# Second attention: rows joined three sequences ahead, one ring for input and residual rows, output bias by TensorE, a new order of a round

### What does this kernel compute?

```python
x = x + attn_a(layernorm(x)); x = x + ffn(layernorm(x))
# attention b, S = 512, D = 512, chunks of 128
q = h @ Wq + bq;  k = h @ Wk + bk;  v = h @ Wv + bv;  gate = sigmoid(h @ Wg + bg)
local = softmax(causal(q_c k_c^T / sqrt(D))) @ v_c      # within a chunk
cross_i = q_i @ state;  state = state + k_i^T v_i       # over earlier chunks
x = x + ((local + cross) * gate) @ Wo + bo              # h = layernorm(x)
x = x + ffn(layernorm(x))   # sigmoid router, 2 of 4 groups, 4 of 16 experts, relu^2 experts, a shared expert
```

### What does the change do?

The rows of a sequence live in one ring of five tiles from their load to their store (`xr`): the join, the layernorm, the addition of Y and the store all act on the same tile, and the copy `xres` is gone. The output bias is split into bf16 parts, laid on three rows, and added by two matmuls with `ones` into Y ahead of the output products. Rows are joined for sequence s+3 instead of s+2, behind `lowered`. On VectorE the statistics come ahead of `lowered`, and `groups` and `choose` (the routing) go between the gate products. On ScalarE the logarithm and exponential, with their table loads, move ahead of the copies of P. On TensorE R0, R1 move behind g1 and L behind V1. GpSimd gathers from T to U1 and scatters from g1 to V3.

```diff
-    ORDER = ("T", "M", "D", "O0", "O1", "X", "y0", "y1", "P", "g0", "U0", "U1", "g1", "g2", "V0", "V1", "V2", "V3",
-             "R0", "R1", "L", "g3", "W")
+    ORDER = ("T", "M", "D", "O0", "O1", "X", "y0", "y1", "P", "g0", "U0", "U1", "g1", "R0", "R1", "g2", "V0", "V1", "L",
+             "V2", "V3", "g3", "W")
     BANKS = {"T": ("F0", "F1"), "M": ("P0",), "D": ("D0",), "O0": ("P0",), "O1": ("P1",), "X": ("D1",), "y0": ("F0",),
-             "y1": ("F1",), "P": ("D1",), "g0": ("F0",), "U0": ("P0",), "U1": ("P1",), "g1": ("F1",), "g2": ("F0",),
-             "V0": ("D0",), "V1": ("D1",), "V2": ("P0",), "V3": ("P1",), "R0": ("F1",), "R1": ("F0",), "L": ("F1",),
+             "y1": ("F1",), "P": ("D1",), "g0": ("F0",), "U0": ("P0",), "U1": ("P1",), "g1": ("F1",), "R0": ("F0",),
+             "R1": ("F1",), "g2": ("F0",), "V0": ("D0",), "V1": ("D1",), "L": ("F1",), "V2": ("P0",), "V3": ("P1",),
              "g3": ("F0",), "W": ("Y0", "Y1")}
-    ACT_EMPTIES = ("D", "O0", "O1", "y0", "y1", "P", "g0", "g1", "g2", "R0", "R1", "L", "g3")
+    ACT_EMPTIES = ("D", "O0", "O1", "y0", "y1", "P", "g0", "g1", "R0", "R1", "g2", "L", "g3")
...
-    GATHER_AT = ("U0", "U1", "g1", "g2", "V0", "V1", "V2", "V3")
-    SCATTER_AT, LATE_AT = ("R1", "L", "g3"), ("T", "D", "O1", "y1", "P")
+    GATHER_AT = ("T", "D", "O1", "y0", "y1", "g0", "U0", "U1")
+    SCATTER_AT = ("g1", "R1", "g2", "V0", "V1", "L", "V2", "V3")
     LAST_AT = ("O1", "U1", "V1", "V3")
     TWO_AT = ("T", "D", "O0", "O1", "X", "y0", "y1", "P", "g0", "U0", "U1", "g1", "g2", "V0", "V1", "V2")
-    RES_AT = "g0"
...
     RAW = 2
-    NXR = 3
+    RING = 5
...
-        bqk, bo = sb("bqk", [P, 2, DT]), sb("bo", [P, H])
-        xin, xres = shared_c.xin, sb("xres", [P, NXR, TB, H])
+        bqk, bo, bo_parts = sb("bqk", [P, 2, DT]), sb("bo", [P, H]), sb("bo_parts", [P, 2 * H], BF16)
+        ring = sb("ring", [P, RING - 2, TB, H])
...
+        def xr(s):
+
+            return shared_c.xin[:, s % RING] if s % RING < 2 else ring[:, s % RING - 2]
...
-                    if ahead and s >= 0:
-                        at_least(sp, ln_done, s + 1)
-                        at_least(sp, res_ready, s + 1)
-                        at_least(sp, x_loaded, 16 * s)
-                        sp.dma_start(xin[:, s % 2], seq_rows(sp, base_d, s + 2)).then_inc(x_loaded, 16)
+                    if 2 <= s + 3 < nseq:
+                        at_least(sp, r_done, s + 4 - RING)
+                        at_least(sp, x_stored, 16 * (s + 4 - RING))
+                        at_least(sp, x_loaded, 16 * (s + 1))
+                        sp.dma_start(xr(s + 3), seq_rows(sp, base_d, s + 3)).then_inc(x_loaded, 16)
...
-                        sp.dma_start(seq_rows(sp, x_out, s - 1), xres[:, (s - 1) % NXR]).then_inc(x_stored, 16)
+                        sp.dma_start(seq_rows(sp, x_out, s - 1), xr(s - 1)).then_inc(x_stored, 16)
...
-                        pool.wait_ge(packed, 3 * (s // BATCH) + (1, 2, 3, 3)[s % BATCH])
...
-                    held, mine = SCATTERS.get(s - 1, ()), SCATTERS.get(s, ())
+                    mine = SCATTERS.get(s, ())
                     for name in ORDER:
-                        if len(held) == 1 and s < nseq and name in LATE_AT:
-                            i = len(SCATTER_AT) + LATE_AT.index(name)
-                            pool.wait_ge(f_done, PASSED[s, name])
-                            scatter(held[0], i // 2, PAIR_OF[i % 2])
                         if 2 <= s + 3 < nseq and name in GATHER_AT:
                             i = GATHER_AT.index(name)
                             at_least(pool, f_done, PASSED[s, name])
                             gather(s + 3, i // 2, PAIR_OF[i % 2])
-                        if name == RES_AT and front:
-                            at_least(pool, c_step, PICKS * (s + 1))
-                            at_least(pool, x_stored, 16 * (s - 1))
-                            at_least(pool, r_done, s - 1)
-                            nc.gpsimd.tensor_tensor(xres[:, (s + 1) % NXR], xin[:, (s + 1) % 2],
-                                                    bo[:].unsqueeze(1).to_broadcast([P, TB, H]),
-                                                    ALU.add).then_inc(res_ready, 1)
...
+                    if ahead or route:
+                        nc.scalar.preload_act_table_set("natural_log_exp_and_others")
...
+                    if ahead or route:
+                        act.wait_ge(dev_var, s + 3)
+                        nc.scalar.activation(lnv[:], var[:], ACT.Ln).then_inc(dev_log, 1)
+                        act.wait_ge(dev_log, s + 3)
+                        nc.scalar.activation(guess[:], lnv[:], ACT.Exp, scale=-0.5).then_inc(dev_guess, 1)
+                        nc.scalar.preload_act_table_set("exp_and_others")
...
                         summed(s, 0)
-                        summed(s, 1)
-                    if front:
-                        gated(n, 1)
-                        gated(n, 2)
-                    if ahead or route:
-                        nc.scalar.preload_act_table_set("natural_log_exp_and_others")
-                        act.wait_ge(dev_var, s + 3)
-                        nc.scalar.activation(lnv[:], var[:], ACT.Ln).then_inc(dev_log, 1)
-                        act.wait_ge(dev_log, s + 3)
-                        nc.scalar.activation(guess[:], lnv[:], ACT.Exp, scale=-0.5).then_inc(dev_guess, 1)
-                        nc.scalar.preload_act_table_set("exp_and_others")
+                    if route:
                         act.wait_ge(dev_ready, s + 3)
-                    if route:
                         if p:
                             act.wait_ge(n_stored, 16 * p)
                             act.wait_ge(f_done, filled(p - 1, "R1"))
                         for b in range(TB):
-                            ins = nc.scalar.activation(rxn[:, b, :], xres[:, p % NXR, b, :], ACT.Identity,
+                            ins = nc.scalar.activation(rxn[:, b, :], xr(p)[:, b, :], ACT.Identity,
                                                        scale=rstd[:, 0, b:b + 1], bias=shift[:, 0, b:b + 1])
                         ins.then_inc(r_done, 1)
-                    if ahead:
-                        if s >= 0:
-                            act.wait_ge(f_done, filled(s, "U1"))
-                        for b in range(TB):
-                            ins = nc.scalar.activation(xn[:, a % 2, b, 0:H - 1], xin[:, a % 2, b, 0:H - 1], ACT.Identity,
-                                                       scale=rstd[:, 1, b:b + 1], bias=shift[:, 1, b:b + 1])
-                        ins.then_inc(ln_done, 1)
+                    if core:
+                        summed(s, 1)
+                    if front:
+                        gated(n, 1)
                     if route:
                         for k in range(KT):
                             act.wait_ge(f_done, filled(p, "R%d" % k))
                             nc.scalar.copy(yT[:, k], bank("R%d" % k)).then_inc(f_act, 1)
+                    if front:
+                        gated(n, 2)
+                    if ahead:
+                        act.wait_ge(dev_ready, s + 3)
+                        if s >= 0:
+                            act.wait_ge(f_done, filled(s, "U1"))
+                        for b in range(TB):
+                            ins = nc.scalar.activation(xn[:, a % 2, b, 0:H - 1], xr(a)[:, b, 0:H - 1], ACT.Identity,
+                                                       scale=rstd[:, 1, b:b + 1], bias=shift[:, 1, b:b + 1])
+                        ins.then_inc(ln_done, 1)
+                    if route:
...
+                    x = xr(s)[:, b, :]
                     for k in range(TOP_K):
                         j = s * PICKS + b * TOP_K + k
                         if k:
                             dve.wait_ge(c_step, j - PICKS)
-                        nc.vector.scalar_tensor_tensor(out=xin[:, s % 2, b, :], in0=yg[:, b, k, :],
-                                                       scalar=routes1.wall[:, j:j + 1], in1=xin[:, s % 2, b, :],
+                        nc.vector.scalar_tensor_tensor(out=x, in0=yg[:, b, k, :],
+                                                       scalar=routes1.wall[:, j:j + 1], in1=x,
                                                        op0=ALU.mult, op1=ALU.add).then_inc(c_step, 1)
...
                         jumps(n)
                         pack(BATCH * n, 1)
                     if i == 1:
-                        pack(BATCH * n + 1, 1)
+                        pack(BATCH * n + 1, 2)
                     if i == 2:
-                        pack(BATCH * n + 2, 2)
+                        pack(BATCH * n + 3, 1)
                     if i == 3:
                         table(n)
 
+                def bias_parts():
+                    one, two = bo_parts[:, 0:H], bo_parts[:, H:2 * H]
+                    own, rest, sum3 = staged[:, 0, :], staged[:, 1, :], staged[:, 2, :]
```

(114 more changed lines are left out.)

### What did one profiled run look like?

One profiled execution on the slowest core, in us unless ns is written; L12 is line 12 of the kernel. 1 busy time (PEld: TensorE's weight loads), 2 busy tenths in 40 slices (PEclk: granted clock), 3 DMA queues, 4 the chain that ended last, 5 costly groups with the idle time before them and its releaser, 6 DMA issues. The chain is left out here.

```text
span 2987.1 us, 56255 instructions
## 1 busy us (share of the span) xinstructions
PE 2581.7 (86%) x16640; PEld 1997.8 (67%) x16656; DVE 2088.0 (70%) x5061; ACT 1484.9 (50%) x3045; POOL 1399.3 (47%) x1605
## 2 busy tenths in 40 slices
PE   6899899999999868889899689888888649999983
PEld 4565566556566546778799577776667548888872
DVE  7887777878778467776556557877787644666754
ACT  3444454445454424555577554444444337666651
POOL 1333332333323317345664164477775635654556
PEclk9999999999999978999999899999999869999996
DMA  4112111112111146666898532244443359888884
GB/s 159 51 51 90 56 51 52 58 52 93 52 51 51 44 166 212 201 204 217 276 325 296 163 107 88 89 148 149 145 145 122 140 207 309 288 300 305 299 271 145
DMA packets 209468, 465.21 MB, mean 156 GB/s; under 512 B 27908, under 2 KB 120196, under 8 KB 208132
## 3 DMA queue, kind: packets, MB, share of 16 engines
q1 hardware_dynamic: 160004, 327.12, 32.1%
q0 software_dynamic: 49152, 134.28, 13.6%
HBM read 217.50 MB, written 243.27 MB: 154 GB/s over the span
## 5 line engine op out<-in xcount | busy, mean ns | idle before, releaser
L381 POOL TENSOR_SCALAR_AFFINE_SELECT a_pt<-a_pt 128x512 f32<-128x512 f32 (+1 forms) x320 | 178.0, 556 | 670.3 <-ACT a_pt L481 669.7
L481 ACT ACTIVATE a_pt<-a_S 128x384 f32<-128x384 f32 (+3 forms) x640 | 254.6, 452 | 267.0 <-PE a_S L779 263.7
L1059 POOL DMA_INDIRECT slots<-f_xn,k_picks x256 | 261.6, 1022 | 243.6 <-PE f_Z L1567 92.7
L2664 POOL DMA_INDIRECT f_yg<-made,k_picks x256 | 254.1, 992 | 171.8 <-PE f_Z L2857 99.2
L629 DVE TENSOR_REDUCE a_mx<-a_FB 128x2 f32<-128x384 f32 (+4 forms) x512 | 276.2, 591 | 27.5 <-PE a_FB L754 14.5
L1835 POOL DMA_INDIRECT k_yg<-made,k_picks x224 | 215.3, 961 | 150.0 <-DVE k_xin L2007 59.8
L751 PE MATMUL a_FB<-a_kb,a_qb 128*128 128x192 bf16 (+4 forms) x1008 | 201.7, 265 | 59.2 <-DVE a_mx L629 51.9
L792 PE MATMUL a_PV<-a_pt,a_vv 128*32 128x192 f32 (+4 forms) x2048 | 198.2, 371 | 2.7 <-POOL a_pt L388 2.6
L1849 POOL DMA_INDIRECT slots<-b_staged,k_picks x160 | 159.4, 996 | 73.3 <-issue 40.2
L751 PEld LDWEIGHTS a_FB<-a_kb,a_qb 128*128 128x128 bf16 x1024 | 102.0, 100 | 136.3 <-DVE a_mx L629 88.6
L779 PE MATMUL a_S<-a_qs,a_ks 97*128 97x384 f32 (+3 forms) x640 | 178.4, 361 | 16.2 <-issue 15.9
(11 more groups left out here) (402 smaller groups left out, 6815.4 us busy)
## 6 DMA issues: line engine op xcount, KB each, us to landing
f_xg<-slots SPq DMA_DIRECT2D x164, 512.0 KB, 6.2
made<-f_ye SPq DMA_DIRECT2D x164, 512.0 KB, 3.9
slots<-a_zeros SPq DMA_DIRECT2D x16, 2560.0 KB, 9.2
a_xin<-in_x SPq DMA_DIRECT2D x16, 512.0 KB, 10.0
x_after_a<-a_xres SPq DMA_DIRECT2D x16, 512.0 KB, 2.9
f_wexp<-in_w_exp SPq DMA_DIRECT2D x8, 1024.0 KB, 11.5
k_xin<-bases SPq DMA_DIRECT2D x16, 512.0 KB, 5.2
x_after_b<-b_xres SPq DMA_DIRECT2D x16, 512.0 KB, 2.9
```

The source lines that it names most:

```text
L381: ins = nc.gpsimd.affine_select(out=v[:, :, 0:P], in_=v[:, :, 0:P], compare_op=ALU.is_ge, fill=0.0, base=0, pattern=[[0, nh], [1, P]], cha ...
L481: nc.scalar.activation(pt[:, u % 4, b * w:(b + 1) * w], S[:, s_bank[2 * u + b], 0:w], ACT.Exp).then_inc(e_done, 1)
L1059: nc.gpsimd.indirect_dma_start(out=slots[GROUP1[s]][:, :], out_offset=bass.IndirectOffsetOnAxis(ap=picks[:, i:i + 1], axis=0), in_=xn[:, s ...
L2664: nc.gpsimd.indirect_dma_start(out=yg[:, b, k, :], out_offset=None, in_=made[s // BATCH][:, :], in_offset=bass.IndirectOffsetOnAxis(ap=pic ...
```

### What were the times without the change?

| | |
|---|---|
| median of 3 runs | 2982.19 us |
| lowest, highest | 2977.14, 2992.47 us |
| the profiled execution | 2988.83 us |
| span of its profile | 2987.1 us |
| TensorE matmuls busy | 2581.7 us, 86% |
| VectorE busy | 2088.0 us, 70% |
| ScalarE busy | 1484.9 us, 50% |
| GpSimd busy | 1399.3 us, 47% |
| mean granted clock of TensorE | 0.933 |

### Did it help?

The kernel now needs 1.6% less time.

The changed kernel took 2937.39 us (median of 4 runs, 2931.99 to 2942.11) against 2984.86 us for the kernel before, run beside it: a ratio of 0.984, with a 95% interval of 0.9806 to 0.9875. The profiled execution took 2933.64 us, with a span of 2931.9 us and a mean granted clock of 0.943. The time fell by 47.5 us. The forecast was 2954 us, within 2930 to 2982.

What follows compares the result with a forecast made beforehand. It took GpSimd to bound the second attention's full rounds and TensorE the earlier ones; 24 us and 8 us saved, less some 4 us of new waits, made 28 us, hence 2954 us, range 2930 to 2982.

Steps and rivals of the forecast that it cites:

- GpSimd is full and sets the middle rounds at 43.3 us: Middle of the second attention: GpSimd has no idle time, and a round with gathers and scatters costs it 43.3 us.
- The 24 us that the forecast took from GpSimd's time: Full rounds of the second attention: the output bias leaves GpSimd, saving 2.7 us in each of nine rounds.
- 1.5 us net in early rounds, 8 us in all: Five or six rounds GpSimd does not bound: joins behind both low parts end most of TensorE's wait, less added costs.
- The two bias products, put at 0.5 us a round: TensorE's two bf16 matmuls adding the output bias: estimated cost 0.5 us, set against the shorter wait.
- GpSimd goes on to bound these at about 40.6 us: Full rounds after the change: GpSimd still sets about 40.6 us, so further gains of TensorE and VectorE there are lost.
- The copies of P hold U back: Slower case, chance 0.08 for over 0.5%: with VectorE's gate-product waits, about 3 us in each of 15, less 24 saved.
- some 4 us are lost to new waits: Second attention: new waits take some 4 us from the summed saving of 32 us, leaving 28.
- The feared waits for VectorE between the gate products: Slower case, chance 0.08 for over 0.5%: VectorE's joins and expert picking make TensorE wait; about 3000 us with P copies.
- the sum: Whole second attention: 24 us from GpSimd's rounds plus 8 us from the others is 32, less some 4, so 28.

### Why was the prediction right, and where its mechanism was wrong?

Times of rounds are given as steps: from VectorE's maximum of D, the scores of a round, in one core round to that in the next, 15 in all. GpSimd issues gathers in the steps up to 13, and scatters from step 6 on.

**The main cause.** GpSimd's addition of the output bias made VectorE stand still in nearly every round. With the bias alone moved to TensorE (ScalarE copies the rows instead), and everything else as before, the kernel took 2944.92 us, 40 of the 47.5 us that the whole change brought (2984.86 to 2937.39). In the trace of the kernel before, beside 15 of 16 such additions (2.4 us each) an instruction of VectorE took 1.8 to 2.9 us longer than its like: a join (the weighted adding of one expert's rows) that takes 0.49 us took 3.0. In the rounds the frozen instruction stood ahead of a low part, of x or of U, that TensorE waits for. In 550 us of the span TensorE waited 11.7 us for the low part of x and 40.0 us for that of U; with the bias alone moved it waited 3.3 and 20.2 us, and in the changed kernel, where the joins stand behind the low parts of U too, both waits are gone.

**"GpSimd is full and sets the middle rounds at 43.3 us": the step that failed.** Full it was, but it did not set the pace. With the bias on TensorE and two more issues of GpSimd where the addition had stood, its sets of gathers still came every 43.8 us, yet the 15 steps took 577.7 us, against 574.8 without the issues and 613.2 before. The gathers were for rows joined a round later, and this slack carried the backlog to the end; in the kernel before VectorE never waited for gathered rows in the whole second attention. The 24 us that the forecast took from GpSimd's time (2.7 us in each of nine rounds) were thus near the truth by luck: steps 6 to 14 fell by 35.6 us (388.5 to 352.9), 27.9 of them with the bias alone, and what came back was the time in which VectorE had stood still.

**The stall was left out.** The forecast weighed the addition by GpSimd's own time. The sign was in the profile: a join of 580 ns on the mean, and an addition of 128x64 of 938 ns, where its like takes 225. Moving the addition to the place behind D, with GpSimd's work unchanged, brought 13.4 us: in steps 3 to 5 the stall was gone and they fell from 39.1, 38.9 and 40.3 us to 36.3, 36.2 and 36.2; later it only moved to another instruction on the same path, and steps 6 to 14 took 387.4 us against 388.5. The Trainium skill, SBUF — State Buffer, section "SBUF: two separate sides", says that VectorE and GpSimd share one pair of ports, which an instruction of VectorE with two inputs in SBUF and an instruction of GpSimd that reads SBUF hold in turn, each to its end, and that the one that starts first gets them. By that rule the join, with both tensors in SBUF, waits for the 2.4 us addition; the trace agrees (3.0 us beside it, 0.49 alone). So does, with the addition moved, the adding of Y, with one input in PSUM, which kept its usual 0.68 us beside it. That the first to start wins the trace does not bear out: most of the held instructions show a start 0.3 to 0.6 us ahead of the addition's, though starts on GpSimd are read only roughly.

**"1.5 us net in early rounds, 8 us in all".** Mis-sized, and credited to the order alone. Steps 2 to 5 fell from 157.5 to 146.9 us, 10.6 us or 2.7 a step, and with the bias alone moved to 146.5, so the order added nothing there. Yet with the addition put back into the changed kernel they took 147.0: the new order takes this wait away by itself as well. The two bias products, put at 0.5 us a round, took 0.38 us each.

**The clock was left out.** Before, behind a wait of 4.9 us for the low part of U, TensorE's next 4.9 us ran at a granted clock of 0.50, the 1.2 GHz level (the stretch, its length, busy us and instructions of TensorE's matmuls and weight loads, VectorE, ScalarE and GpSimd, then the granted clock, the DMA share and GB/s):

```profile
2104.00:2108.90 4.90, 0.02 (x1) 0.00 (x0) 4.76 (x9) 1.88 (x2) 3.91 (x4) 0.87 0.54 161
2108.90:2113.80 4.90, 4.86 (x12) 3.87 (x13) 3.69 (x9) 0.00 (x0) 3.86 (x4) 0.50 0.37 109
```

A product into b_DB took 0.63 us there instead of 0.39. Over the 15 steps the mean granted clock was 0.95 before and 0.98 after, and 0.99 with the bias alone moved. No run parts what the wait cost from what the lower clock behind it did.

**"GpSimd goes on to bound these at about 40.6 us".** Right for the new order, for steps 9 to 13 only (mean 41.1 us). With half of the scatters left out of the changed kernel all these steps took 36.8 us and the time fell by 21.7 us; with two more issues a round they took 42.4 to 45.2 us. Gather and join share a round now, so the slack is short: steps 6 to 8 ran it down at 36.8 us, then GpSimd set the pace. These two issues cost 20.8 us in the new order; in the old one, with the bias moved, they had cost 4.3 us, which is inside the spread of the runs.

**"The copies of P hold U back", and "some 4 us are lost to new waits".** The wait was named rightly, at 17.8 us in 14 waits (1.3 us each). The feared waits for VectorE between the gate products came to 10.9 us. Together these 28.7 us are far more than the 4 us of the sum, but old waits of 68.1 us went, so that TensorE's waits in the same 550 us fell to 32.6 us, and the new ones did not turn the time round.

**The two ends of the phase** were not in the sum. The stretch behind the last maximum fell by 11.3 us, from 77.9 to 66.6, 5.1 of them since VectorE finishes the variances ahead of the packing in the last round (with the old order in that round alone it took 71.7 us again). The stretch before the first maximum grew by 7.7 us. The splitting of the bias, which stands there, is not the cause: with the bias alone moved it is there too, and the stretch did not grow (about 43 us, against 44.2 before). In the changed kernel the joins of one more sequence stand in it, right behind their gathers, and VectorE waited four times for rows, 15.2 us in all, where it had not waited for rows before:

```profile
1716.68 2.08 DVE L2005 SCALAR_TENSOR_TENSOR b_ring<-k_yg,k_wall,b_ring 128x256 f32<-128x256 f32 x4 [7.74 <-DMA k_yg<-made,k_picks]
```

That this is what costs the 7.7 us was not tried alone.

**What the order brought.** Beyond the bias it brought 7.5 us (2944.92 to 2937.39). By the two traces the 15 steps fell by 6.2 us (574.8 to 568.6) and the stretch behind them by about 12, while the one ahead of them grew by about 8. With the addition put back into the changed kernel as work that nothing reads, the time was 2959.95 us, so beside the addition the order was worth about 25 us (from 2984.86). The two parts take the same wait away, so they don't add up: moving the bias is worth 40 us in the old order and 22.6 us in the new one, where it is GpSimd's own time that it saves, and the order is worth about 25 us beside the addition and 7.5 us without it.

### What carries over to other kernels?

Price an instruction of GpSimd that reads SBUF by what VectorE does beside it, not by GpSimd's own time: look for a group of VectorE whose mean is above its usual time. A full engine bounds a loop only once its slack is used up: look whether anyone waits for its product, ask how many rounds lie between the product and its use, and test with more of the same work. Joining in the round of the gather saved little here and made GpSimd's load count.

### What did the runs show of the hardware?

- An addition of 128x1024 by GpSimd, both inputs in SBUF (2.35 to 2.58 us), held up instructions of VectorE with two inputs in SBUF by 1.8 to 2.9 us, even one of 128x64 (3.09 us instead of 0.22). An addition of VectorE with one input in PSUM was not held up beside it (0.68 us, as elsewhere).
- Indirect transfers issued by GpSimd did not do this: with 34 of them a full round, joins took 486 ns.
- One input was no safeguard: beside the moved addition, adding a constant to a 128x4 tile in place in SBUF was held up by 1.96 and 2.92 us (0.17 us elsewhere). The Trainium skill, SBUF — State Buffer, section "Who interferes with whom", counts tensor_scalar among the operations that can take both ports; the trace agrees.
- Two more indirect transfers a round, 2.5 us of GpSimd, cost 4.3 us, inside the spread of the runs, in one order of the round and 20.8 us in the other.
